# Two attention layers with routed experts: normalisation, routing, scatter and the first experts moved under the attention

**Profile.** One profiled execution on the slowest core, in us unless ns is written; L12 is line 12 of the kernel. 1 busy time (PEld: TensorE's weight loads), 2 busy tenths in 40 slices (PEclk: granted clock), 3 DMA queues, 4 the chain that ended last, 5 costly groups with the idle time before them and its releaser, 6 DMA issues.

```text
span 1153.2 us, 25962 instructions
## 1 busy us (share of the span) xinstructions
PE 807.8 (70%) x10514; PEld 609.3 (53%) x10514; DVE 621.6 (54%) x1368; ACT 333.4 (29%) x555; POOL 288.6 (25%) x278
## 2 busy tenths in 40 slices
PE   3597778774244787787878787864700999999980
PEld 1365556653223565666666566653400788887650
DVE  6398579984043477777676758667400122221342
ACT  2254444441011132322323222221200333333330
POOL 5122015607433102011010000001775000000775
PEclk9599798987576598988989879887755999999995
DMA  4987895601339124150515233000112566664332
GB/s 113 201 184 113 184 200 123 138 2 61 107 95 215 37 80 92 54 130 25 121 37 125 48 88 57 16 3 22 62 50 82 160 190 189 189 192 138 104 97 71
DMA packets 123504, 120.96 MB, mean 105 GB/s; under 512 B 12355, under 2 KB 109072, under 8 KB 120336
## 3 DMA queue, kind: packets, MB, share of 16 engines
q1 hardware_dynamic: 117264, 106.97, 38.5%
q0 software_dynamic: 6144, 12.60, 3.7%
HBM read 68.28 MB, written 50.85 MB: 103 GB/s over the span
## 4 chain that ended last, share of the span: by engine, by line
PE 34%; DVE 23%; POOL 14%; issue 14%; DMA 8%; SPq 5%; ACT 1%; POOLq 0%; DVEq 0%; ACTq 0%
PE psN L1472 9%; POOL x_slots L609 5%; POOL tables L630 5%; DVE wide_all L690 4%; PE psS L1649 4%; DMA tables<-in_L_ffn_w 4%; PE psS L1435 4%; PE psN L1814 3%; PE psS L1642 3%; DVE wide_all L897 3%; POOL x_slots L559 3%; DVE granules L904 2%; DVE rden L700 2%; DVE rden L702 2%; DMA X<-in_L_attn_x 2%
## 5 line engine op out<-in xcount | busy, mean ns | idle before, releaser
L1300 ACT ACTIVATE wide_all<-wide_all 128x1024 f32<-128x1024 f32 x80 | 84.6, 1057 | 256.2 <-DVE wide_all L897 244.0
L904 DVE TENSOR_REDUCE granules<-psS 128x16 f32<-128x1024 f32 x80 | 97.8, 1223 | 93.3 <-PE psS L1649 81.6
L1472 PE MATMUL psN<-wide_all,vals 128*32 128x192 f32 (+3 forms) x2048 | 129.0, 324 | 24.9 <-DVE wide_all L690 19.1
L1435 PE MATMUL psS<-qs,ks 48*64 48x64 bf16 (+7 forms) x2048 | 111.3, 248 | 28.9 <-issue 10.5
L690 DVE SCALAR_TENSOR_TENSOR wide_all<-wide_all,cap 128x1024 f32<-128x1024 f32 x80 | 109.6, 1396 | 32.6 <-ACT wide_all L1212 32.2
L1472 PE MATMUL psN<-wide_all,ones_pad 128*32 128x192 f32 (+3 forms) x2048 | 122.1, 319 | 0.0
L1435 PEld LDWEIGHTS psS<-qs,ks 48*64 48x64 bf16 (+1 forms) x2048 | 89.8, 114 | 56.6 <-issue 33.4
L630 POOL DMA_INDIRECT tables<-y_slots,slots_at x64 | 61.2, 957 | 201.5 <-DMA y_slots<-tables 182.3
L1212 ACT ACTIVATE wide_all<-psS 128x1024 f32<-128x1024 f32 x80 | 81.3, 1023 | 103.2 <-PE psS L1435 103.2
L1357 ACT ACTIVATE wide_all<-psS,tables 128x256 f32<-128x256 f32 x160 | 62.8, 474 | 164.4 <-PE psS L1804 116.8
L1642 PE MATMUL psS<-ks,qs 48*64 48x128 bf16 (+3 forms) x1024 | 58.8, 259 | 71.0 <-DVE granules L904 63.8
(11 more groups left out here) (250 smaller groups left out, 1168.8 us busy)
## 6 DMA issues: line engine op xcount, KB each, us to landing
tables<-in_L_ffn_w SPq DMA_DIRECT2D x80, 256.0 KB, 3.2
qs<-scr_q SPq DMA_DIRECT2D x32, 384.0 KB, 6.2
ks<-scr_k SPq DMA_DIRECT2D x32, 384.0 KB, 9.5
scr_q<-q_parts SPq DMA_DIRECT2D x32, 192.0 KB, 4.5
scr_k<-k_parts SPq DMA_DIRECT2D x32, 192.0 KB, 2.8
tables<-x_slots SPq DMA_DIRECT2D x40, 128.0 KB, 2.4
y_slots<-tables SPq DMA_DIRECT2D x40, 128.0 KB, 3.2
scr_q<-q_parts SPq DMA_DIRECT2D x32, 128.0 KB, 2.6
```

Of the source, the lines that this page charges most:

```text
L904: dve.tensor_reduce(out=granules[:, 16 * i:16 * (i + 1)], in_=psS[0][:].rearrange("p a (g c) -> p (a g) c", c=BLK), axis=AX.X, op=ALU.max) ...
L1300: act.activation(probs[i], probs[i], ACT.Exp).then_inc(exp_done, 1)
L1435: last = pe.matmul(ps[r:r + BLK, w, at:at + width], kb[r:r + rows, p, t0 + BLK * b:t0 + BLK * (b + 1)], qb[r:r + rows, p, t0 + BLK * b:t0 ...
L1472: last = pe.matmul(psN[u][VW * g:VW * (g + 1), to:to + width], stationary, probs[i][:, from_:from_ + width], start=(k == 0 and b == 0 and ...
```

**Old kernel.**

- Median of 3 runs: 1159.28 us (1147.84 to 1159.74)
- Profiled execution: its own time / its span: 1155.28 us / 1153.2 us
- Busy, share of span: PE, PEld, DVE, ACT, POOL: 70%, 53%, 54%, 29%, 25%
- Mean granted TensorE clock: 0.837

**Computes.**

```python
xn = _layernorm(x)
x = x + attn0(xn)                 # 16 heads of 8, causal, scores clipped to +-10
      + ffn0(xn)                  # top-1 of 8 experts, at most 512 tokens each in order of tokens;
                                  # expert: 128x128 and a bias, times the gate's probability
xn = _layernorm(x)
x = x + attn1(xn)                 # 38 offsets back, a bias by offset and head, a sigmoid gate
      + ffn1(xn)                  # top-2 of 8 experts, 128 -> 512 gelu -> 128, and a shared expert
```

**Patch.**

- The turned tokens of all eight steps stay in SBUF (XNT); the copy of them in DRAM and its reads are gone. The logits of all tokens are one group of 32 products a layer.
- Layer 0: all steps are normalised by the end of step 0, in place of one step three ahead. Choice and slots come in step 2, the scatter in steps 3 and 4, experts 0 to 7 in steps 5 to 7, three a step, with loads and stores issued by GpSimd.
- Layer 1: two steps are normalised a step, until all are; choice in step 3, slots in step 4, the scatter in step 5.
- The gather of layer 0's results has two buffers. Loads of layer 1's blocks wait for the scatter only: their buffers no longer overlap the bias tables, of which one split copy is gone, unused before.

```diff
+FIRST_EXPERTS = NS - 3
-        tables = sb("tables", [P, 9 * TW // 2])
+        tables = sb("tables", [P, 4 * TW])
-        at, block_bufs = 0, {}
+        at, block_bufs = 2 * TW, {}
-        xnT = [sb(f"xnT{u}", [P, SC]) for u in range(2)]
+        XNT = sb("XNT", [P, NS * SC])
...
@@ sync @@
-                if layer[0]:
-                    sp.dma_start(scr_x[at], xnT[step % 2][:]).then_inc(xnT_kept, 16)
...
-            sp.wait_ge(maxed, UNITS * B)
-            sp.wait_ge(biased, len(ADDED) * B)
-            sp.wait_ge(scored, UNITS * TOTAL)
             sp.wait_ge(slots_in, 32 * NT)
...
@@ gpsimd @@
+            def load_expert(e):
+
+                u = e % 2
+                if e >= 2:
+                    pool.wait_ge(x0_turned, e - 1)
+                pool.dma_start(x0[u].rearrange("p (a d) -> p a d", d=D),
+                               x_slots[e * CAP:(e + 1) * CAP, :].rearrange("(a p) d -> p a d", p=P)).then_inc(x0_in[u], 16)
...
             def body(s, first, last):
-                if s + 2 < NS:
+                if s == 0:
+                    power(5)
+                    low(2)
+                    power(6)
+                    power(7)
+                elif s + 2 < NS and s != 3:
                     low(s + 2)
...
-                if last:
-                    pool.wait_ge(xn_done, NS)
-                    pool.wait_ge(slots0_done, 1)
-                    pool.wait_ge(spare_in, 16 * NS)
-                    scatter0(0, NT)
+                if s == 1:
+                    split_table()
+                if s == 3:
+                    scatter0(0, NT // 2)
+                    low(s + 2)
+                if s == 4:
+                    scatter0(NT // 2, NT)
+                    pool.wait_ge(slots0_in, 16 * NT)
+                    load_expert(0)
+                    load_expert(1)
             steps(body)
...
+            for e in range(2, E):
+                load_expert(e)
+                store_expert(e - 2)
+            store_expert(E - 2)
+            store_expert(E - 1)
             gather0(0)
+            gather0(1)
             power(NS)
-            gather0(1)
+            gather0(2)
             low(NS)
...
-                if last:
+                if at == 5:
                     scatter1(0, NT)
@@ vector @@
-            moments_of(2)
-            normalise(2)
+            for step in range(2, 5):
+                moments_of(step)
+                normalise(step)
...
             def body(s, first, last):
                 n = 2 * s
+                e = 3 * (s - FIRST_EXPERTS)
                 clip(n, 0)
                 if n >= 2:
                     add_out(n - 2)
+                if e > 0:
+                    add_bias0(e - 1)
                 clip(n, 1)
...
@@ tensor @@
+                if e >= 0:
+                    turn_expert(e)
                 score(n, 3)
+                if e > 0:
+                    pe.wait_ge(y0_done, e)
                 weigh(n, 0)
...
+                if e >= 0:
+                    pe.wait_ge(heads_done, n)
+                    expert(e)
+                    pe.wait_ge(rest_done, 2 * min(s + 2, NS - 1) + 1)
+                    turn_expert(e + 1)
                 score(n + 1, 0)
...
-            pe.wait_ge(x_done, B)
-            pe.wait_ge(wt1_done, WT1)
-            turn0(0)
-            for e in range(E):
...
@@ tensor, layer 1 @@
+            pe.wait_ge(x_done, B - 1)
             turn(NS)
             project(NS)
+            pe.wait_ge(rest_done, 2 * NS + 1)
             gate(NS)
+            layer[0] = 0
+            pe.wait_ge(rest_done, 2 * NS + 2)
+            out_project(1, B - 1)
+            layer[0] = 1
+            pe.wait_ge(x_done, B)
             values1(NS)
...
```

More of the change, by code:

```diff
@@ L242, in weighed_by, with normal_T @@
             return 3 * n + (1, 1, 2, 2, 3)[i]
-        def added_by(n, i):
-            return len(ADDED) * (n - B) + sum(a <= i for a in ADDED)
         def pair_of(i, w):
             return i // 2 + 4 * (i % 2) + 2 * w
-        def routes_now(s):
-            return s % NS == NS - 2
+        def normal_T(step, start=0, width=SC):
+            return XNT[:, step % NS * SC + start:step % NS * SC + start + width]
         def normal_tile(step, t):
@@ L415, in body1 @@
                 load_maxima(n + 1 - B)
-                rows = (BLOCKS * SLOTS - B * T) // NS
-                fill_slots(B * T + (s - NS) * rows, rows)
+                rows = (BLOCKS * SLOTS - B * T) // 2
+                if s - NS < 2:
+                    fill_slots(B * T + (s - NS) * rows, rows)
                 if not last:
@@ L478, in store @@
                 sp.dma_start(out_tiles[:, bass.ds(s * ST, ST), :], acc[u][:]).then_inc(stored[u], 16)
[L479 to L484, removed]
+            with sp.Fori(0, NS // 2) as i:
                 for u in range(2):
@@ L531, in _, with split_table @@
             low(1)
[L532 to L553, removed]
+            for step in range(2, 5):
+                power(step)
+            def split_table():
+                pool.wait_ge(query_table_in, 32)
+                pool.tensor_copy(query_parts[:, 0], query_table).then_inc(table_step, 1)
+                pool.wait_ge(table_step, 1)
+                pool.tensor_tensor(query_table, query_table, query_parts[:, 0], ALU.subtract).then_inc(table_step, 1)
+                pool.wait_ge(table_step, 2)
+                pool.tensor_copy(query_parts[:, 1], query_table).then_inc(table_step, 1)
             def scatter0(start, end):
+                if start == 0:
+                    pool.wait_ge(xn_done, NS)
+                    pool.wait_ge(slots0_done, 1)
+                    pool.wait_ge(spare_in, 32)
                 for t in range(start, end):
@@ L574, in _ @@
-            steps(body)
[L576 to L584, removed]
-                                            bass.IndirectOffsetOnAxis(ap=slots0_s[:, t:t + 1], axis=0)).then_inc(yg_in, 16)
@@ new lines, in gather0 @@
+            def gather0(at):
+                if at == 0:
+                    for u in range(2):
+                        pool.wait_ge(y0_stored[u], 16 * E // 2)
+                if at >= 2:
+                    pool.wait_ge(streamed, at - 1)
+                for t in range(ST):
+                    pool.indirect_dma_start(acc[at % 2][:, t, :], None, y_slots0,
+                                            bass.IndirectOffsetOnAxis(ap=slots0_from[:, at * ST + t:at * ST + t + 1], axis=0))\
+                        .then_inc(yg_in[at % 2], 16)
@@ L612, in body1 @@
             def body1(s, first, last):
+                at = s - NS
                 if s + 2 < 2 * NS:
                     low(s + 2)
-                if s + 3 < 2 * NS:
-                    power(s + 3)
-                if s + 4 < 2 * NS:
-                    gather0(s + 4 - NS)
-                if last:
+                for step in (2 * at + 3, 2 * at + 4):
+                    if step < NS:
+                        power(NS + step)
+                        if step + 2 < NS:
+                            gather0(step + 2)
+                if at == 5:
                     scatter1(0, NT)
@@ L806, in slots0 @@
                 a, b = places(1, 2, 1)
+                assert count[0] == PLACED_AT
                 link(dve.tensor_scalar(rt[a], rt[b], float(CAP), None, ALU.is_lt))
@@ L828, in body @@
                 clip(n, 2)
-                if last:
-                    slots0()
+                if s == 0:
+                    moments_of(5)
                 clip(n, 3)
@@ L834, in body @@
                 clip(n, 4)
-                if s + 3 < NS:
-                    moments_of(s + 3)
+                if s == 0:
+                    normalise(5)
+                    moments_of(6)
+                if s == 1:
+                    split_bias()
+                if s == 2:
+                    choose0()
                 clip(n + 1, 0)
@@ L984, in slots1 @@
                 a, b = places(3, 4, 2)
+                assert count[0] == PLACED1_AT
                 link(dve.tensor_tensor(filled[:], rt[a][:, NT - 1, :], totals[:, NT - 1, :], ALU.add))
@@ L1039, in body1 @@
                         split(s + 2)
-                    if last and u == 0:
-                        slots1()
                     if not (first and u == 0):
                         finish(1 - u, n + u - 1)
-                    if u and s + 3 < 2 * NS:
-                        stream(s + 3 - NS)
-                        moments_of(s + 3)
+                    if u and at == 4:
+                        slots1()
+                    if ahead < 2 * NS:
+                        stream(ahead - NS)
+                        moments_of(ahead)
                     if ranks:
@@ L1049, in body1 @@
                     add_bias(n + u, 2)
-                    if u and s + 3 < 2 * NS:
-                        normalise(s + 3)
                     if ranks:
@@ L1057, in body1 @@
                     add_bias(n + u, 3)
+                    if ahead < 2 * NS:
+                        normalise(ahead)
```

(143 more changed lines are left out.)

297 lines of the change are left out of this document (121 added, 176 removed).

**After the run.** Change in run time: -4.5%.

The changed kernel takes 1100.73 us (1096.16 to 1105.84, 4 runs), the one before 1153.56 us (1145.15 to 1159.74, 4 runs): a ratio of 0.9548, 95% interval 0.9459 to 0.9636. It is faster by about 53 us, where 90 were forecast. The profiled execution took 1102.16 us, its span is 1100.4 us.

The account below looks back on a forecast made before the run. The prediction took two serial stretches, behind each layer's attention, as removable time: 1159 - 123 removed + 33 of costs = 1069 us, between 1040 and 1100, with chance 0.94 of being faster by over 1%.

Parts of the forecast that it names:

- 123 us of removal: Both serial stretches, behind layer 0's and layer 1's attention: 71 + 52 us were expected to fall away.
- 33 us of cost: Sum of allowances for moved work: 15 experts, 5 normalisations, 10 stall in layer 0, and 3 in layer 1.
- the 3 us for layer 1: Layer 1's attention: slack on every engine was claimed, so moved work was allowed 3 us there.
- the 71 us: Behind layer 0's attention: scatter, experts and first gather, 260.7 to 331.7 us, counted as serial; 71.0 us fall away.
- the tail: From the first gather's issue to the second sequence's ranks, 331.7 to 395.4 us: these 63.7 us stay.
- experts 15 us: Layer 0's attention: the experts' 13.1 us of TensorE and 7.8 of VectorE work, with round trips, cost 15 us.
- 10 us of stall: Layer 0's attention: allowance for scatter on GpSimd between the next loads' low parts and first expert waiting for all 32 tiles.
- two more normalisations: Before layer 0's first score: two more steps normalised, 4.4 us each, 9 us together, half given back later.
- nearly all of the 54.4 us: TensorE's wait behind layer 1's scatter and its first block's loads: nearly all of 54.4 us falls away, counted as 52.
- The slower end: In-order queues double layer 0's last five steps, 26 us each: 130 us cost, 1174 us; slower by over 1%, chance 0.03.

**Why the prediction was wrong, point by point.**

What the prediction wanted gone is gone: two serial stretches, and that is why the kernel is faster. The main cause of the measured 53 us: the way from layer 0's attention to layer 1's fell by 54.7 us and the way from layer 1's attention to its experts by 57.9 us, and the attentions that took in the work, with the prologue, grew by 63.9 us. The prediction expected 123 us of removal against 33 us of cost and named 1069 us, where 1100.73 were measured. The removal was 112.6 us. So the step that failed is the cost, 63.9 us in place of 33, and most of all the 3 us for layer 1, which measured 17.5.

- **Forecast: the 71 us from the scatter's first transfer to the end of the first gather fall away, and the tail behind them stays.** This step failed by 16 us; 54.7 fell. 11.5 us of the 71 were never serial: the scatter of the kernel before began at 260.7 us, layer 0's last clip came at 272.2 us. Another 9.6 us stay behind the last clip: the last expert's store and the gather, which need that expert and stand on the chain of the changed kernel from 313.6 to 328.2 us. On the other side 4.4 us of the tail went, the time between the first gather and the next statistics, in which the second gather is now issued.
- **Forecast: experts 15 us and 10 us of stall.** The measured price is 30 us. With the experts put behind layer 0's attention, that attention took 224.0 us instead of 254.0. Both parts came out a little above their sizes: TensorE's matmuls there took 15.3 us less (180.1 instead of 195.4), and one wait of TensorE for the end of the chain of routing, scatter and load, 12.26 us long, was gone. Behind the attention the experts cost 23.7 us, so hiding them lost 6.3 us in these two stages (10.8 in the kernel, 1090.8 against 1101.6, the rest in stages that were not edited). The loss is that wait. With the experts' loads freed of the scatter alone, the attention took 242.9 us and the kernel 1085.3: without the wait, the hidden experts cost 18.9 us, less than behind the attention. The gain came from hiding the scatter, and the price from an in-order engine that met the first expert too early.
- **Forecast: two more normalisations ahead of the first clip cost 9 us, half of it given back.** The first clip came 12.3 us later. On VectorE the two cost 9.2 us, as forecast. The rest is TensorE's order, which was not counted: the first score, at 40.9 us in the kernel before, now stands behind the turns and the transposes of layer 1's weights, at 61.7 us. That the normalisations are a loss is not shown: with two of them moved back behind the first clip, the first clip came 5.0 us earlier only, the last clip came 5.7 us later, and the time stayed the same within its spread.
- **Forecast: layer 1 has slack on every engine, 3 us allowed.** Among the costs this failed most: its attention grew by 17.5 us, from 414.7 to 432.2. The first five steps, which took in the normalisations, the logits and the routing, became 35.6 us longer and the last three only 18.3 us shorter. The growth is not idle time. TensorE was idle for 85.2 us of the stage in the changed kernel and for 86.9 us with layer 1's old schedule, but the same 5,200 matmuls kept it busy for 347.0 us and for 321.4 us, at a mean granted clock of 0.82 against 0.88. As a mean of two levels, 2.4 and 1.2 GHz, that is 36% of 432 us at the lower one against 24% of 408 us, 156 against 98 us. The old schedule alone made the attention 23.5 us shorter. With about 5 us of VectorE work taken out of three of the second normalisations it became 13.9 us shorter, 9.6 of them in the three steps that were edited: the wait ahead of the ranks in the second step fell from 3.51 to 1.84 us, and the ranks behind it ran in 0.63 instead of 1.06 us. How the rest divides between the normalisations, the logits and the routing no run tells. The Trainium skill states in "TensorE: Matmul & The Clock Gate", section "HAM oscillation — how this bites in real kernels", that a wait for a DMA between short bursts of matmuls lets the next burst start at the throttled clock, and reckons half of the throttled time as the penalty. By that rule 58 us more at the lower clock cost an estimated 29 us; the trace agrees nearly, with 25.6 us more of busy time, though the waits here are for VectorE.
- **Forecast: nearly all of the 54.4 us behind layer 1 fall away.** This held, and a little more: 57.9 us. The last of the layer's scatter transfers is issued at 777 us, 47 us before the last exponential. With layer 1's schedule and scatter as before, the kernel took 1126.3 us, 24.7 more; 17.9 of them stand in the attention and the way behind it, the rest mostly in stages that were not edited.
- **The slower end**, all of layer 0's last five steps doubled, did not come: only the sixth step has a long wait for a load, 41.7 us against 29.9.

What stays open: of the 34.1 us by which layer 0's clips grew, about 4 are not the experts', and no run tells the logits in one lump from the routing there. Two things nearly balance in it: TensorE's pauses without a visible wait grew from 15.2 to 28.1 us in these clips, and its waits for VectorE shrank from 24.8 to 20.2 us. No run puts layer 0's scatter alone back behind its attention. The stage from the first block to the end is 4.1 us shorter, which wasn't examined.

**What to carry to other kernels.**

Count a serial stretch from the end of the work it follows, not from its own first instruction, and leave in it what needs the last of the moved work. Move first what occupies an idle engine (here GpSimd's scatter). Work that moves under a stretch whose engines are over 80% busy is not free there: here eight experts cost 18.9 us hidden and 23.7 us behind it, and a single wait of an in-order engine for their input, 12.3 us, made hiding them a loss. So place the moved work late enough that its input is there. Where short bursts of matmuls alternate with another engine's work, an instruction put ahead of what TensorE waits for can cost more than its own time, since the matmuls behind a longer wait can run at the lower clock.

**What the runs showed of the hardware that was not expected.**

A VectorE delay was multiplied: with 5.4 us of its instructions left out in three steps of layer 1, these steps became 9.6 us shorter, in one profile of each kernel.

TensorE also stops inside a group of like matmuls with nothing to wait for, in both kernels. Timeline of the kernel after, the queue of transfers (SPq) and TensorE:

```profile
85.59 9.58 SPq L313 DMA_DIRECT2D qs<-scr_q  x2
95.22 8.92 SPq L313 DMA_DIRECT2D ks<-scr_k  x2
...
105.30 0.27 PE L1483 MATMUL psN<-wide_all,vals 128*32 128x64 f32 x1 [8.32 <-issue]
```

and of the kernel before:

```profile
104.69 8.89 SPq L327 DMA_DIRECT2D ks<-scr_k  x2
...
113.06 0.53 PE L1472 MATMUL psN<-wide_all,vals 128*32 128x192 f32 x2 [4.77 <-issue]
```

Both stand where the issue of two transfers took 9 us instead of about 1, right behind the copies of the bias lines to DRAM. The change moved those copies one step ahead, and the pauses with them. Two later pauses of the kernel after, 4.79 us up to 216.0 and 3.69 us up to 276.7 us, stand beside no such slow issue.

What the pauses share is a transfer of another queue, which the page of both kernels lists so (packets, MB, share of 16 engines):

```profile
q8 instruction: 74, 1.21, 0.5%
```

Each of its 74 transfers is a block of 16 KB. By the start and length of each transfer in the traces, one such block landed inside each of the two pauses shown, at 103.8 and at 111.7 us, and TensorE went on 1.5 and 1.4 us later. It is the same in all three pauses of over 3 us in layer 0's clips before, and in four of five after (1.3 to 1.5 us later); the one of 5.56 us that ends at 173.5 us has no such block in it. So it is likely that TensorE waited there for its instructions. What made these blocks late, the transfers in flight or something else, wasn't tried.
